# A decoder in two layers: the maxima of the mask attention added as bias of ScalarE's exponentials, and all of the experts' ReLU on ScalarE

### Which function is being tuned?

```python
# cross attention: 16 heads of 8, additive mask
logits = jnp.einsum('btnd,bfnd->bnft', k, q) + bias
weights = jax.nn.softmax(logits, axis=-1)
attn = jnp.einsum('bnft,btnd->bfnd', weights, v)
...
# 8 experts, top 2, computed for every token
for e in range(E):
    h = jax.nn.relu(x_flat @ W1[e] + b1[e])
    out = out + cw[:, e:e + 1] * (h @ W2[e] + b2[e])
```

### What does the change do?

The maxima are reduced with a negated result, and VectorE's subtraction is gone. ScalarE takes the exponential of each head by itself, 64 columns at a time, with that head's negated maximum as the bias: eight instructions for a half in place of one. VectorE's piece that held the subtractions now holds the mask addition and the reduction of the second half, which stood in the piece before. ScalarE does both halves of the experts' ReLU, one after the other in the same piece; VectorE's piece for it is empty. The order strings are unchanged; the counts of the semaphores follow.

```diff
                     v.wait_ge(sig("c_soft"), n_ + 2 * q + 1)
-                    v.tensor_reduce(mx[:, t % 2, q, :], Pr[:, t % 2, q, :, :], AX.X, ALU.max).then_inc(sig("c_soft"), 1)
-
-                def shifted(t, q):
-
-                    v.wait_ge(sig("c_soft"), i * 24 + 6 * t + 2 * q + 2)
-                    pr = Pr[:, t % 2, q, :, :]
-                    v.tensor_tensor(pr, pr, mx[:, t % 2, q, :].unsqueeze(2).broadcast_to([P, 8, S]),
-                                    ALU.subtract).then_inc(sig("c_soft"), 1)
+                    v.tensor_reduce(mx[:, t % 2, q, :], Pr[:, t % 2, q, :, :], AX.X, ALU.max, negate=True).then_inc(sig("c_soft"), 1)
...
                         yield "B24"
                         masked(t, 0)
+                        yield "B24"
                         masked(t, 1)
-                        yield "B24"
-                        shifted(t, 0)
-                        shifted(t, 1)
...
-                    if e < E:
-                        v.wait_ge(sig("w1_ps"), i * 16 + 2 * e + 2)
-                        if e >= 2:
-                            v.wait_ge(sig("w2_ps"), i * 8 + e - 1)
-                        v.tensor_scalar(hid[:, e % 2, 1, :], PC[:, 1, :], mb1[:, 2 * e + 1:2 * e + 2], 0.0, ALU.add,
-                                        ALU.max).then_inc(sig("hid_dve"), 1)
...
-                            act.wait_ge(sig("c_soft"), i * 24 + 6 * t + q + 5)
-                            pr = Pr[:, t % 2, q, :, :].rearrange("p a s -> p (a s)")
-                            act.activation(pr, pr, ACT.Exp).then_inc(sig("exp_ready"), 1)
+                            act.wait_ge(sig("c_soft"), i * 16 + 4 * t + 2 * q + 2)
+                            for a_ in range(8):
+                                pr = Pr[:, t % 2, q, a_, :]
+                                ins = act.activation(pr, pr, ACT.Exp, bias=mx[:, t % 2, q, a_:a_ + 1])
+                            ins.then_inc(sig("exp_ready"), 1)
...
-                    act.activation(hid[:, e % 2, 0, :], PC[:, 0, :], ACT.Relu, bias=mb1[:, 2 * e:2 * e + 1]).then_inc(sig("hid_act"), 1)
+                    act.activation(hid[:, e % 2, 0, :], PC[:, 0, :], ACT.Relu, bias=mb1[:, 2 * e:2 * e + 1]).then_inc(sig("hid_one"), 1)
+                    act.wait_ge(sig("w1_ps"), i * 16 + 2 * e + 2)
+                    act.activation(hid[:, e % 2, 1, :], PC[:, 1, :], ACT.Relu,
+                                   bias=mb1[:, 2 * e + 1:2 * e + 2]).then_inc(sig("hid_two"), 1)
```

TensorE's scores of tile t wait for the mask addition of the second half of tile t - 1, as before; its count is now another:

```diff
-                        pe.wait_ge(sig("c_soft"), i * 24 + 6 * t - 3)
+                        pe.wait_ge(sig("c_soft"), i * 16 + 4 * t - 1)
```

More of the change, by code:

```diff
@@ L500, in mask @@
                 if not first(i):
-                    sp.wait_ge(sig("c_soft"), i * 24 - 3)
+                    sp.wait_ge(sig("c_soft"), i * 16 - 1)
                 sp.dma_start(maskE[:, :, :], m_v[i]).then_inc(sig("mask_loaded"), 16)
@@ L1137, in masked @@
                 def masked(t, q):
-                    n_ = i * 24 + 6 * t
+                    n_ = i * 16 + 4 * t
                     v.wait_ge(sig("cs_ps"), (i * T + t) * 4 + q + 3)
@@ L1877, in turned @@
                         if t < T - 1:
-                            pe.wait_ge(sig("c_soft"), i * 24 + 6 * (t + 1) + 2 * q + 1)
+                            pe.wait_ge(sig("c_soft"), i * 16 + 4 * (t + 1) + 2 * q + 1)
                         for a_ in range(4):
@@ L1909, in up @@
                         if e >= 1:
-                            pe.wait_ge(sig(("hid_act", "hid_dve")[c_]), i * 8 + e)
+                            pe.wait_ge(sig(("hid_one", "hid_two")[c_]), i * 8 + e)
                         hi, lo = mw1h[:, e, P * c_:P * c_ + P], mw1l[:, e, P * c_:P * c_ + P]
@@ L1933, in chain_c @@
                     yield f"X{e}"
-                    pe.wait_ge(sig("hid_act"), i * 8 + e + 1)
-                    pe.wait_ge(sig("hid_dve"), i * 8 + e + 1)
+                    pe.wait_ge(sig("hid_one"), i * 8 + e + 1)
+                    pe.wait_ge(sig("hid_two"), i * 8 + e + 1)
                     pe.wait_ge(sig("acc"), i * 8 + e + 1)
```

### What did one profiled run look like?

One profiled execution on the slowest core, in us unless ns is written; L12 is line 12 of the kernel. 1 busy time (PEld: TensorE's weight loads), 2 busy tenths in 40 slices (PEclk: granted clock), 3 DMA queues, 4 the chain that ended last, 5 costly groups with the idle time before them and its releaser, 6 DMA issues.

```text
span 2469.1 us, 71668 instructions
## 1 busy us (share of the span) xinstructions
PE 2138.6 (87%) x30636; PEld 1576.1 (64%) x30652; DVE 1900.0 (77%) x6078; ACT 1140.0 (46%) x2019; POOL 457.2 (19%) x948
## 2 busy tenths in 40 slices
PE   4477898898989899898989989898988989898887
PEld 2345676666667666666767666676666667666655
DVE  5456778787887878788788878878787888877654
ACT  2244545445454544545455544545454454544322
POOL 3121212121121212112121211212121121211000
PEclk8799899898999989899999989999998999999999
DMA  4000000000000000000000000000000000000000
GB/s 114 7 5 8 2 15 6 15 6 8 9 6 15 6 15 6 9 8 6 15 6 15 6 10 7 6 15 6 15 6 11 6 7 15 6 4 6 5 6 5
DMA packets 64046, 27.39 MB, mean 11 GB/s; under 512 B 32600, under 2 KB 62624, under 8 KB 63728
## 3 DMA queue, kind: packets, MB, share of 16 engines
q1 hardware_dynamic: 61568, 22.35, 3.6%
q10 hardware_dynamic: 2160, 0.45, 0.1%
HBM read 18.60 MB, written 4.19 MB: 9 GB/s over the span
## 4 chain that ended last, share of the span: by engine, by line
PE 55%; DVE 26%; ACT 10%; issue 5%; POOL 2%; SPq 1%; DMA 0%; DVEq 0%; POOLq 0%
PE PC L1940 6%; PE PB L1807 4%; PE PA L1627 3%; DVE acc L1244 3%; PE PB L1752 3%; PE PA L1632 2%; DVE nmx L1070 2%; PE PA L1613 2%; PE PC L1807 2%; PE PB L1743 2%; PE PB L1774 2%; ACT room_seg L1367 2%; PE PB L1793 2%; PE PC L1912 2%; PE PC L1819 2%
## 5 line engine op out<-in xcount | busy, mean ns | idle before, releaser
L1940 PE MATMUL PC<-mw,room_hidden 128*128 128x128 f32 x2048 | 258.2, 279 | 4.1 <-ACT room_hidden L1455 2.5
L1940 PEld LDWEIGHTS PC<-mw,room_hidden 128*128 128x128 f32 x2048 | 239.6, 192 | 17.3 <-issue 7.7
L554 POOL TENSOR_TENSOR rs<-var,mhalf 128x8 f32<-128x8 f32 (+1 forms) x64 | 75.6, 1182 | 868.5 <-DVE var L794 340.9
L1070 DVE TENSOR_REDUCE nmx<-PB 128x16 f32<-128x1024 f32 x128 | 156.3, 1221 | 71.2 <-PE PB L1752 71.2
L1398 ACT ACTIVATE room_turn<-PB 128x512 f32<-128x512 f32 x256 | 138.6, 594 | 101.3 <-PE PB L1774 100.6
L1807 PEld LDWEIGHTS PB<-Vx,room_turn 128*64 128x64 f32 x4096 | 137.3, 144 | 67.9 <-ACT room_turn L1398 40.5
L1807 PE MATMUL PB<-Vx,room_turn 128*64 128x54 f32 x4096 | 154.2, 231 | 14.9 <-ACT room_turn L1398 14.8
L1244 DVE SCALAR_TENSOR_TENSOR acc<-PC,cwt,acc 128x128 f32<-128x128 f32 x512 | 143.3, 342 | 19.9 <-PE PC L1940 19.9
L1455 ACT ACTIVATE room_hidden<-PC,mb 128x512 f32<-128x512 f32 x128 | 87.6, 684 | 127.3 <-PE PC L1914 127.3
L1276 ACT ACTIVATE room_cturn<-PC 128x512 f32<-128x512 f32 x128 | 69.4, 594 | 128.1 <-PE PC L1880 127.2
L1090 DVE RECIPROCAL rc<-PB 128x16 f32<-128x16 f32 x128 | 32.6, 255 | 112.3 <-PE PB L1807 112.1
(11 more groups left out here) (373 smaller groups left out, 5530.2 us busy)
## 6 DMA issues: line engine op xcount, KB each, us to landing
xin<-in_x_dram SPq DMA_DIRECT2D x16, 256.0 KB, 3.2
ctxn<-in_ctx_dram SPq DMA_DIRECT2D x16, 256.0 KB, 2.8
out_dram<-acc SPq DMA_DIRECT2D x16, 256.0 KB, 2.3
idsb<-in_itok_BxS_dram SPq DMA_DIRECT2D x32, 64.0 KB, 2.7
maskE<-in_mask_Bx1xSxS_ff_dram SPq DMA_DIRECT2D x16, 128.0 KB, 2.3
room_cturn<-in_L_ffn_W_dram SPq DMA_DIRECT2D x1, 1024.0 KB
room_hidden<-in_L_ffn_W_dram SPq DMA_DIRECT2D x2, 256.0 KB
w_in<-in_L_attn_W_in_dram ACTq DMA_DIRECT2D x1, 274.0 KB, 3.5
```

The lines of the kernel that those rows point to most:

```text
L554: pool.tensor_tensor(dst, src, mhalf[:, 0:k], ALU.pow).then_inc(sig(done), 1)
L1070: v.tensor_reduce(nmx[:, t % 2, :], PB[:, :, :].rearrange("p k (a s) -> p (k a) s", s=S), AX.X, ALU.max, negate=True).then_inc(sig("shift_ ...
L1940: ins = mm(PC[:, 2, tile(t)], hid[:, e % 2, c_, tile(t)], mw2[:, 2 * e + c_, :], start=(c_ == 0), stop=(c_ == 1))
```

### How long did it take before?

| | |
|---|---|
| median of 3 runs | 2473.92 us (2468.55 to 2475.32) |
| the profiled execution | 2470.88 us, span 2469.1 us |
| TensorE matmul busy | 2138.6 us, 87% |
| VectorE busy | 1900.0 us, 77%, 6078 instructions |
| ScalarE busy | 1140.0 us, 46%, 2019 instructions |
| GpSimd busy | 457.2 us, 19% |
| chain that ended last | PE 55%, DVE 26%, ACT 10%, issue 5%, POOL 2% |
| granted TensorE clock, mean | 0.941 of full speed |
| one round (TensorE's L1807 of the chain at 1047.46 and at 1188.53) | 141.07 us |

### What happened to the run time?

The edit cost 2.6% of the run time.

| | before | after |
|---|---|---|
| median | 2474.45 us (2468.55 to 2475.32, 4 runs) | 2538.09 us (2537.35 to 2538.73, 4 runs) |
| ratio, 95% interval | | 1.0262, 1.0246 to 1.0279 |
| span of the profiled execution | 2469.1 us | 2536.3 us |
| mean granted clock | 0.941 | 0.931 |

The change made the kernel 64 us slower. 26 us had been forecast, and the time lies inside the range given, near its upper end.

The account below looks back on a forecast made before the run. TensorE, busy 87% of the span, was taken to bound the steady rounds. 5 us lost against 2.5 won a round, over 14 to 15 rounds, made about 36 us, say 26 after slack: 2500 us, between 2450 and 2545.

Parts of the forecast that it names:

- 5 us a round lost in the mask attention: Mask attention: fourth tile's stall 2.5 to 3 us, second and third tiles about 1, moved mask addition about 1.
- 2.5 won in the experts: Experts' ReLUs leaving VectorE: three stand in the chain late in a round, worth about 2.2 us a round, perhaps 3.
- the moved mask addition, put at "about 1 us" a round: Second half's mask addition goes behind six other VectorE instructions; the next scores wait for it, about 1 us.
- 300 to 345 ns for one of 64 columns: One short exponential on ScalarE: some 255 ns for 64 columns, and a bias column seeming to cost 90 ns.
- 250 us more of ScalarE: Split exponentials: 4 us more in each of 64 tiles, some 250 us in all, mostly fitting ScalarE's idle time.
- The stall expected at the fourth tile: Fourth tile's longer exponentials delay the copies of the other attention's weights, which TensorE uses: a stall of 2.5 to 3 us.
- the forecast's 3.5 to 4: Split exponentials' loss a round: 2.5 to 3 us stall at the fourth tile, about 1 us at second and third together.
- 2.2 us a round: Gain from moving VectorE's experts' ReLUs, three of them in the chain in a round's late stretch; perhaps 3 us.
- The subtractions: off the path: VectorE's 128 removed subtractions of 683 ns, 87 us; of the work removed, the path was said to hold only some ReLUs.

### Why was the prediction right in its direction and wrong in its size?

The forecast was 26 us slower, made of 5 us a round lost in the mask attention and 2.5 won in the experts, and it was 64 us.

**The main cause: two costs of about 70 us each.** Take a kernel with the ReLU moved and the subtractions gone, its exponentials not split and the maxima not applied: 2435.99 us, 1.1% faster than before. On it either cost alone makes the loss. Taking VectorE's mask addition of a tile's second half out of its old place and putting it behind six instructions of another chain gave 2507.42 us, 71 us more. Splitting the exponentials by heads gave 2502.83 us, 67 us more. Both together, the change as made, gave 2538.09, about 102 us more. (By the ratios to the kernel before, timed beside each, it is 66, 63 and 93 us.) So the two overlap by some 36 us. The kernel before stands 32 to 38 us above that base, which leaves the 64.

Each cost is part waiting and part slower matmuls, as TensorE's times in the profiled executions show. The moved addition kept it busy for 55 us more with the same 30652 matmuls (2102.5 and 2157.4 us) and idle for 24 us more; the split, 38 us and 28 us; both together, 52 us and 52 us. The idle parts about add up, so the overlap lies in the slower matmuls. The time at half clock was 204 us without either, 357 with the move, 295 with the split and 350 with both. Against the kernel before, which had 291 us at half clock, the kernel after is busy for only 15 us more and idle for 52 us more: most of what the two costs lose by the clock, the other two parts of the change give back.

**The step that failed: the moved mask addition, put at "about 1 us" a round.** The forecast named the six instructions and the scores that wait for them, but gave no working for the 1 us. In waits it was nearly right: that for the mask addition grew from 23.2 to 62.0 us over 14 rounds, 2.8 each, and the wait for ScalarE's gate just behind it shrank from 19.3 to 2.4 us, 1.2 each; 1.6 us remains. But the round grew by 5.6 us, and the sum had no term for the clock. In the long wait the granted clock falls to 0.50, 8 us of matmuls behind it run at 1.2 GHz, and every one of 13 steady rounds has a second such stretch about 18 us behind the wait, where without the move 3 of 13 have one. In that second stretch four matmuls of 512 columns take 3.78 us instead of 1.99. The 55 us of longer busy time are 3.9 us a round, which with the 1.6 makes up the 5.6.

Two more observations say that this is the clock. With the ReLU moved alone, rounds of the same work took 139.9, 142.2 and 144.7 us at a mean clock of 0.98, 0.96 and 0.94; TensorE was idle for 14.6, 14.6 and 14.2 us in them, and busy for 125.3, 127.6 and 130.5. And with the long wait of the kernel after filled by 14 matmuls whose result nobody reads, three rounds held 3.4 to 4.7 us at half clock in place of 17, and took 143.0 to 143.3 us against 146.8, though the wait ended no earlier. The other ten rounds of that run fell to half clock a little later, and the whole run gained only 0.35% (2527.10 us).

The Trainium skill ("TensorE: Matmul & The Clock Gate", section "What's actually happening") says that the array's clock has two levels, half and full, set by how busy TensorE has been. The trace agrees on the two levels: windows of 1 us show 0.50 or 1.00, with a value between only where it changes.

**The exponentials: near in size per round, in part by luck, and the end left out.** The forecast took 300 to 345 ns for one of 64 columns and added them up to 250 us more of ScalarE. One lasts 336 ns, but they overlap and come every 245 ns, so it is 173 us more (250.7 against 77.7), and 2.7 us more in a tile instead of 4. The Trainium skill ("ScalarE: Activation LUTs", section "What ACT_TABLE_LOAD costs") gives 280 ns and 0.833 ns a column for an activation with a bias from memory, an estimate of 333 ns here, and an overlap of about 93 ns between neighbours; the measured 336 and 245 ns agree. The stall expected at the fourth tile, 2.5 to 3 us, was 1.3. Still the steady rounds grew by 3.6 us through the split alone (140.7 to 144.3), as the forecast's 3.5 to 4. That is luck: TensorE's waits for ScalarE's two kinds of weight copies went from 29.7 to 60.4 us, which is some 2 us a round, and the rest is the clock, which the forecast did not have. Not in the forecast at all: behind the last steady round the split costs another 17 us (299 to 316). Fewer chains are left there to hide anything, but that this is the reason was not tested.

**The ReLU: the size right, the path wrong.** 2.2 us a round was forecast from three of VectorE's ReLUs on the chain that ended last; with the ReLU moved alone a round is 1.9 us shorter and the kernel 18 us faster (2449.94 against 2467.83). But TensorE did not wait less: it was idle for 330.5 us before and 332.2 with the ReLU moved, as its waits for ScalarE grew by what those for VectorE fell. It was busy for 23 us less (2138.6 and 2115.9), and the time at half clock fell from 291 to 240 us. So the gain came by the clock, and that it had the forecast size is luck. Why the rounds keep full clock more often with the ReLU moved stays open. In the kernel after, ScalarE's ReLUs stand on the chain in place of VectorE's, which looked as if nothing had been won; only the run with this part alone showed the gain.

**The subtractions: off the path.** The forecast gave them nothing. Without them it was 14 us less, within the spread of the runs; TensorE's idle time was the same (332.2 and 329.9 us).

### What carries over to other kernels?

When engines walk through pieces of several chains in a fixed order, moving an instruction into the next piece isn't free even where the total work falls: read what stands between the two pieces and who waits for that result. Price a new wait of TensorE by the granted clock behind it as well as by its length; here the idle time alone was less than a third of the move's cost (24 of 79 us). And a change of several parts should be timed by parts: this one held a gain of 18 us, hidden by two losses of about 70 us each. Last, an instruction on the chain that ended last is not by that a saving of its length: VectorE's ReLUs stood on it, and taking them off left TensorE's idle time as it was.

### What was not expected of the hardware?

- With the mask addition moved, half clock came back in a second stretch about 18 us behind the wait, while TensorE was busy three quarters of the time in between (1328 to 1337: 6.68 of 9.00 us at clock 1.00, then 0.56). The same short pauses stand there in the run without the move, where in 10 of 13 rounds the clock stayed at 1.00. What tips it was not found.
- Rounds of the same kernel with the same work came out at three lengths, 139.9 us with one stretch at half clock, 142.2 with two and 144.7 with three (ReLU moved alone), so the mean of a few rounds can mislead by up to 3%.
